# Layer 0's neighbour sums made of matmuls of 64 rows into two banks, added on VectorE, and each block's product moved to a later visit

### What is the reference?

```python
h0 = maximum(layernorm(x), 0)              # x: 6250 x 128; 206250 edges sorted by destination
def mean_agg(h):                           # mean over a node's incoming edges
    return segment_sum(h[src], dst, n) / maximum(count(dst), 1)
def sage(h, Wl, bl, Wr):
    return mean_agg(h) @ Wl.T + bl + h @ Wr.T
h = relu(batch_norm(sage(h0, Wl0, bl0, Wr0), gamma0, beta0))    # 128 -> 256
h = relu(batch_norm(sage(h, Wl1, bl1, Wr1), gamma1, beta1))     # 256 -> 256
out = x + log_softmax(sage(h, Wl2, bl2, Wr2))                   # 256 -> 128
```

### What was edited?

Each sum matmul becomes two, one over rows 0 to 63 of the tile and one over rows 64 to 127, into banks 2 and 3 of the same visit; both banks are thus used in every visit. VectorE copies one bank, adds the other and then scales. The 98 pairs lie in steps 1 to 12 instead of 0 to 12, and wait at step 1 until VectorE has added the halves of the block before. A block's product is made in step 0 of the visit three after its own (the last but one at step 5 of the closing visit) instead of step 4 of the visit two after.

```diff
--- before.py
+++ after.py
@@ -166,7 +166,7 @@
 
     def swept(layer, u):
 
-        return NB + sbase[layer] + u + 1
+        return 2 * NB + sbase[layer] + u + 1
 
     def places(layer, u):
 
@@ -215,6 +215,11 @@
             o += dense_lin[layer].get(t, []) + lin_at[layer].get(t, [])
         lins.append(o)
         assert sorted(lins[layer]) == list(range(NB)), lins[layer]
+
+
+
+    made0 = {(b + 3, 0): b for b in range(NB - 2)}
+    made0[NB, 5] = NB - 2
 
     def products(layer, t):
 
@@ -381,9 +386,6 @@
         tables = [None] + [nc.dram_tensor(f"table{k}", [N, rowf[k]], F16).ap() for k in (1, 2)]
         table_dmas = 16 * 5
         sum_bank, turned_bank = [None, 0, 5], [None, 1, 6]
-
-        def agg_bank0(c):
-            return (2, 3)[c % 2]
 
         def agg_banks(layer, u):
 
@@ -645,7 +647,7 @@
                         n = step_groups(i)
                         act.wait_ge(t_cells, 2 * t + 2)
                         if i == 0 and c >= 2:
-                            act.wait_ge(t_agg, c - 1)
+                            act.wait_ge(t_agg, 2 * (c - 1))
                             act.wait_ge(d_store[c % 2], 16 * (c // 2))
                         act.copy(blk[c % 2][:, :, :].rearrange("p a (d g) -> p a d g", d=GD)[:, :, :, GPS * i:GPS * i + n],
                                  cells[t % 2][:, :, 0:n * NA].rearrange("p d (g a) -> p a d g", g=n)).then_inc(a_cells, 1)
@@ -684,8 +686,8 @@
                         act_group_count((t - TG - 8) // 3)
                     if t in ln_at and ln_at[t] in act_groups:
                         act_relu(ln_at[t])
-                    if c >= 2 and i == 6:
-                        b = c - 2
+                    b = made0.get((c, i - 2))
+                    if b is not None:
                         act.wait_ge(t_lin, b + 1)
                         if b == 0:
                             act.wait_ge(p_lo, len(act_groups))
@@ -875,6 +877,19 @@
                 ins = dve.tensor_tensor(o[:, 0:q, :, :], iota2[:, 0:w, :].unsqueeze(1).to_broadcast((P, q, w, 2)),
                                         place.unsqueeze(2).to_broadcast((P, q, w, 2)), ALU.is_equal)
             ins.then_inc(v_hot, 1)
+
+        def dve_mean0(c, own):
+
+            mean = agm[:, c % 2, 0, :].rearrange("p (g d) -> p g d", d=GD)
+            first, last = (bank[2 + h][:, 0:BD].rearrange("p (d g) -> p g d", d=GD) for h in range(2))
+            dve.wait_ge(t_agg, 2 * (c + 1))
+            dve.tensor_copy(mean, first).then_inc(v_own, 1)
+            dve.wait_ge(v_own, own.up())
+            dve.tensor_tensor(mean, last, mean, ALU.add).then_inc(v_halves, 1)
+            dve.wait_ge(v_halves, c + 1)
+            dve.wait_ge(d_rcb[c % 2], 16 * (c // 2 + 1))
+            dve.scalar_tensor_tensor(mean, mean, 1.0 / S0, rcb[:, c % 2, :].rearrange("p (g d) -> p g d", d=GD), ALU.mult,
+                                     ALU.mult).then_inc(v_mean, 1)
 
         def dve_mean(v, banks, scale, sums_no, col=0):
 
@@ -1085,9 +1100,10 @@
                     elif what == "count":
                         dve_count(q, own)
                     if c >= 2 and i == 2:
-                        dve_mean(c - 2, [agg_bank0(c - 2)], 1.0 / S0, c - 1)
-                    if c >= 2 and i == 11:
-                        dve_stats(0, c - 2)
+                        dve_mean0(c - 2, own)
+                    b = made0.get((c, i - 6))
+                    if b is not None:
+                        dve_stats(0, b)
                     if c == NB and i == 2:
                         heads = [c0 for c0, _ in batches]
                         dve.wait_ge(v_count, len(batches))
@@ -1129,7 +1145,7 @@
                     elif (c, i) == (NB, 6):
                         dve.wait_ge(t_isp, 2)
                         dve.tensor_copy(isp[:, :], bank[4][:, P:P + 1]).then_inc(v_isp, 1)
-            dve_mean(NB - 1, [agg_bank0(NB - 1)], 1.0 / S0, NB)
+            dve_mean0(NB - 1, own)
             dve.wait_ge(t_tot, 1)
             dve.tensor_scalar(cut[:, 0:1], bank[6][:, 0:1], float(E), None, ALU.is_equal).then_inc(v_own, 1)
             dve.wait_ge(v_own, own.up())
@@ -1174,11 +1190,15 @@
                     if g == n - 1:
                         ins.then_inc(t_cells, 1)
 
-        def pe_agg(s, view, m, a, part, b):
+        def pe_agg(c, a, part):
 
             r = P if a < FULL else LAST
-            return pe.matmul(bank[b][:, 0:BD], view[0:r, a, part, m * P:m * P + P], blk[s][0:r, a, :],
-                             start=(a, part) == (0, 0), stop=(a, part) == (FULL, 1))
+            for h in range(2):
+                rows = slice(HE * h, min(HE * h + HE, r))
+                ins = pe.matmul(bank[2 + h][:, 0:BD], small[rows, a, part, :], blk[c % 2][rows, a, :],
+                                start=(a, part) == (0, 0), stop=(a, part) == (FULL, 1))
+                if (a, part) == (FULL, 1):
+                    ins.then_inc(t_agg, 1)
 
         def pe_linear0(c):
 
@@ -1270,20 +1290,18 @@
                     elif what == "ends":
                         pe_ends(q, 1 + sum(w == "turn" and k < t for k, (w, _, _) in chores.items()))
                     if c >= 1:
-                        if i == 0:
+                        if i == 1:
                             pe.wait_ge(a_cells, NST * c)
-                            if c >= 3:
-                                pe.wait_ge(v_mean, c - 2)
-                        upto = len(work) * (i + 1) // NST
+                            if c >= 2:
+                                pe.wait_ge(v_halves, c - 1)
+                        upto = len(work) * i // (NST - 1)
                         for a, part in work[done:upto]:
                             if c == 1:
                                 parts_here(pe, group_of[a])
-                            ins = pe_agg((c - 1) % 2, small, 0, a, part, agg_bank0(c - 1))
+                            pe_agg(c - 1, a, part)
                         done = upto
-                        if i == NST - 1:
-                            ins.then_inc(t_agg, 1)
-                    if c >= 2 and i == 4:
-                        b = c - 2
+                    b = made0.get((c, i))
+                    if b is not None:
                         pe.wait_ge(v_mean, b + 1)
                         pe.wait_ge(a_h0, min(c - 1, NG))
                         pe.wait_ge(v_wr0, 1)
@@ -1293,8 +1311,8 @@
                     if 1 <= c <= NG and i == 10:
                         a0, n, r = groups[c - 1]
                         parts_here(pe, c - 1)
-                        if c >= 2:
-                            pe.wait_ge(a_z, 2 * (c - 1))
+                        if c >= 3:
+                            pe.wait_ge(a_z, 2 * (c - 2))
                         for a in range(a0, a0 + n):
                             ins = pe.transpose(bank[7][:, P * (a - a0):P * (a - a0) + r], X[0:r, a, :], ident[0:r, 0:r])
                         ins.then_inc(t_h0, 1)
```

More of the change, by code:

```diff
@@ L361, in gnn_program @@
             sem(n) for n in ("v_lnvar", "v_scales", "v_norm", "v_hi", "v_lo", "v_wr0", "v_mean", "v_stats"))
-        v_spr, v_sums, v_isp, v_tot, v_flag, v_aggr, v_bn, v_lo1, v_lo2, v_z1, v_z2, v_dd, v_fin, v_own = (
-            sem(n) for n in ("v_spr", "v_sums", "v_isp", "v_tot", "v_flag", "v_aggr", "v_bn", "v_lo1", "v_lo2",
+        v_spr, v_sums, v_isp, v_tot, v_flag, v_aggr, v_bn, v_halves, v_lo1, v_lo2, v_z1, v_z2, v_dd, v_fin, v_own = (
+            sem(n) for n in ("v_spr", "v_sums", "v_isp", "v_tot", "v_flag", "v_aggr", "v_bn", "v_halves", "v_lo1", "v_lo2",
                              "v_z1", "v_z2", "v_dd", "v_fin", "v_own"))
```

### What does the profiler show before the change?

The page is one execution under the profiler, slowest core; times in us unless marked ns, Lnnn a source line. Parts: engine busy times, 40 slices in busy tenths (PEclk is TensorE's granted clock), DMA queues, the critical chain, the costliest instruction groups (busy, mean ns, idle before and its releaser), DMA issues.

```text
span 1448.5 us, 31226 instructions
## 1 busy us (share of the span) xinstructions
PE 1346.0 (93%) x13585; PEld 826.5 (57%) x13585; DVE 580.8 (40%) x1081; ACT 521.0 (36%) x848; POOL 566.5 (39%) x562
## 2 busy tenths in 40 slices
PE   1399999999998999999999999999999899999997
PEld 1277777777776777664444444444447654444445
DVE  6977777776869862121111111102111212221223
ACT  4887878788787783430000000000000420000001
POOL 3424140404132000005666666665661025666640
PEclk9999999999999999999999999999999999999999
DMA  5234554445454442446666666665652588898983
GB/s 165 98 148 156 198 197 179 158 150 209 186 205 179 146 162 88 165 138 214 224 221 215 229 226 206 226 229 192 222 186 79 163 303 309 302 322 321 323 301 98
DMA packets 91988, 291.14 MB, mean 201 GB/s; under 512 B 17538, under 2 KB 53012, under 8 KB 88612
## 3 DMA queue, kind: packets, MB, share of 16 engines
q1 hardware_dynamic: 63596, 228.73, 43.9%
q0 software_dynamic: 21824, 55.44, 12.2%
q10 hardware_dynamic: 6424, 4.88, 1.1%
HBM read 197.78 MB, written 91.22 MB: 200 GB/s over the span
## 4 chain that ended last, share of the span: by engine, by line
PE 78%; ACT 6%; DMA 5%; DVE 4%; issue 4%; POOL 3%; ACTq 0%; DVEq 0%; SPq 0%; POOLq 0%
PE bank L1603 28%; PE bank L1180 15%; PE cells L1603 12%; PE cells L1172 6%; PE bank L1848 3%; DMA hots<-table,src_i 2%; PE cells L1213 2%; PE cells L1669 2%; POOL hots L514 2%; ACT ring L650 2%; PE bank L1606 2%; ACT junk L598 2%; PE bank L1186 1%; PE bank L1188 1%; PE bank L2023 1%
## 5 line engine op out<-in xcount | busy, mean ns | idle before, releaser
L514 POOL DMA_INDIRECT hots<-table,src_i x444 | 420.5, 947 | 457.3 <-DMA table<-parts 220.1
L1603 PE MATMUL bank<-ring,parts 128*128 128x500 f16 x2058 | 461.8, 374 | 0.0
L650 ACT CAST ring<-cells 128x980 f16<-128x980 f32 (+1 forms) x325 | 338.2, 1058 | 103.4 <-PE cells L1172 96.3
L1180 PE MATMUL bank<-ring,parts 128*128 128x250 f16 (+1 forms) x2450 | 319.3, 272 | 2.7 <-ACT ring L650 2.3
L1603 PEld LDWEIGHTS bank<-ring,parts 128*128 128x128 f16 x2058 | 192.4, 96 | 225.0 <-issue 11.5
L875 DVE TENSOR_TENSOR hots<-iotas,tab 128x980 f16<-128x980 f16 (+3 forms) x262 | 245.2, 995 | 4.6 <-ACT tab L614 4.5
L1180 PEld LDWEIGHTS bank<-ring,parts 128*128 128x128 f16 (+1 forms) x2450 | 216.5, 98 | 35.2 <-ACT ring L650 3.1
L1603 PE MATMUL cells<-ring,parts 128*128 128x500 f16 (+1 forms) x980 | 217.5, 375 | 0.0
L721 ACT ACTIVATE agmg<-cells,isp 128x124 f32<-128x124 f32 x20 | 7.3, 365 | 473.7 <-PE cells L1222 473.7
L1603 PEld LDWEIGHTS cells<-ring,parts 128*128 128x128 f16 (+1 forms) x980 | 91.4, 96 | 114.0 <-issue 11.1
L1172 PE MATMUL cells<-hots 64*128 64x49 f16 x4670 | 106.0, 186 | 38.8 <-DVE hots L875 35.4
(11 more groups left out here) (209 smaller groups left out, 971.9 us busy)
## 6 DMA issues: line engine op xcount, KB each, us to landing
ring<-c_blocks SPq DMA_DIRECT2D x120, 750.0 KB, 6.3
c_blocks<-ring SPq DMA_DIRECT2D x25, 3062.5 KB, 10.7
ring<-c_blocks SPq DMA_DIRECT2D x40, 812.5 KB, 6.6
rcb<-rc_row SPq DMA_DIRECT2D x69, 125.0 KB, 8.5
hots<-table,src_i POOLq DMA_INDIRECT x444
Z<-in_x_dram SPq DMA_DIRECT2D x4, 768.0 KB, 5.9
table<-parts SPq DMA_DIRECT2D x2, 1536.0 KB
table<-parts ACTq DMA_DIRECT2D x2, 1536.0 KB
```

The lines of the kernel that those rows point to most:

```text
L514: pool.indirect_dma_start(out=got[layer][:, 5 * (r % NGOT) + i, :], out_offset=None, in_=tables[layer], in_offset=bass.IndirectOffsetOnAxi ...
L650: act.copy(blk[c % 2][:, :, :].rearrange("p a (d g) -> p a d g", d=GD)[:, :, :, GPS * i:GPS * i + n], cells[t % 2][:, :, 0:n * NA].rearran ...
L1180: return pe.matmul(bank[b][:, 0:BD], view[0:r, a, part, m * P:m * P + P], blk[s][0:r, a, :], start=(a, part) == (0, 0), stop=(a, part) == ...
L1603: ins = pe.matmul(bank[b][:, 0:2 * BD].rearrange("p (s d) -> p s d", s=2), lhs, ring[0:r, :, BD * a:BD * a + BD], start=(a, part) == (0, 0 ...
```

### What were the times without the change?

| | before |
|---|---|
| median of 3 runs | 1445.32 us (1442.02 to 1447.06) |
| profiled execution | 1450.31 us, span 1448.5 us |
| TensorE busy | 1346.0 us (93%) |
| VectorE, ScalarE busy | 580.8 us (40%), 521.0 us (36%) |
| sums of layer 0 (L1180), 2450 matmuls | 319.3 us, mean 272 ns |
| cells of layer 0 (L1172) from `hots`, 4670 matmuls | 106.0 us, mean 186 ns |
| casts of layer 0 (L650), 325 | 338.2 us, mean 1058 ns |

### What happened to the run time?

New time over old: 1.0256, so slower.

The kernel after takes 1483.06 us (median of 9 runs, 1479.34 to 1490.13), against 1446.75 us for the kernel before, measured beside it (10 runs). The ratio is 1.0256, with a 95% interval of 1.0234 to 1.0278: 2.6% slower. The profiled execution has a span of 1489.2 us, 40.7 us more than before.

The account below looks back on a forecast made before the run. TensorE was taken as the bound from 100 to 340 us, busy 230.86 of 240. Switches saved 24 x 12 x 0.13 us, 37 us, of which about 30 would arrive, giving 1415 us, range 1392 to 1437.

Parts of the forecast that it names:

- The halves run side by side: In the sums on TensorE, two 64-row halves on different rows and banks overlap, so a pair still costs about 0.10 us.
- The way to the slow side: In the sums, halves that do not overlap cost 255 us more, about 1700 us in all; slower had chance 0.13.
- The loss between sums and cells goes: On TensorE, 0.13 us lost per switch from 128-row sums to 64-row cells vanishes, 37 us over 24 visits x 12 switches.
- About 30 of these 37 us arrive: Over the whole kernel, about 30 us of the 37 us saved on TensorE's switches was expected to shorten the time.
- ScalarE as the coming limit: In steps that also carry its samples and rows, ScalarE, waiting 81.2 us for cells before, becomes the limit.
- VectorE's extra work, held to cost little: On VectorE, one more operation of about 0.4 us per visit; one set of sum banks should not stall TensorE.

### Why was the prediction wrong?

The prediction was 1415 us, in a range of 1392 to 1437, with a chance of 0.81 for faster; the kernel takes 1483.06 us, against 1446.75 before.

**The cause.** TensorE ran out of code. Its instructions come by DMA in packets of 16 KB, some 256 instructions each. Around the 3 MB store of a counted block, in most visits of layer 0 (a visit is the 13 steps on one block of destinations), no such packet starts for 8 to 12 us. Before, at most 454 TensorE instructions went by in such a pause. The change doubles the sums to 4900 matmuls with 4900 weight loads and makes each step shorter, so that up to 514 instructions go by in a pause, and TensorE stops in the middle of a run that waits for nothing in the program: 21 times in layer 0, 43.6 us, against twice and 1.9 us before. Every one of these stops lies at the same point of a count by 256 of TensorE's instructions, where a packet's worth ends, and each ends 2.2 to 2.8 us after a packet has started. A stop of 2 to 3.5 us is mostly followed by 3.4 us at half clock, of which there were 61.4 us instead of 3.4 until the last sum of layer 0. With the store cut into four pieces that leave room for the code, and nothing else altered, the changed kernel took 1444.5 us, 38.6 us less, and the gaps fell to 7.5 us. The same pieces made the old kernel slower, 1458.2 us against 1449.73 measured beside it.

On these refills the Trainium skill, "Runtime: NRT & Kernel Launch", section "Instruction fetch mechanics", says that code is refilled in blocks of 16 KiB, 256 instructions, while the current one runs, and that the cost is "mostly hidden". The size agrees with the trace (129 packets, 2.11 MB; 19 packets more for 4900 instructions more). That the cost is hidden does not hold for the changed kernel, with its 43.6 us.

**The halves run side by side: right, on thin evidence.** The prediction read that from the pace of the cells (the 64-row matmuls that count edges): 18 ns for 49 columns, against 20 for as many columns of whole rows. Halves that fully overlap would take some 10 (an estimate, half of the 20), so the rows hardly showed it. The result does: sixteen half matmuls span 1.02 to 1.03 us, what eight whole ones did. The way to the slow side that it named, halves that do not overlap and 1700 us, did not come about. The Trainium skill, "TensorE: Matmul & The Clock Gate", Part 3, section "The mechanism", has it that matmuls on different rows of the array run at the same time, and the trace agrees.

**The loss between sums and cells goes, 0.13 us a switch, 37 us in all: right in kind, too small in size.** A step of eight pairs takes 1.12 us instead of 1.33, so 0.21 us were saved, 60 us over 24 x 12 switches if nothing else had come in. That is the 0.21 us of idle weight loading that the old trace has ahead of the cells; the prediction took a smaller figure, a step of 1.33 us less its own price for the matmuls.

**About 30 of these 37 us arrive: this step failed.** Layer 0, from the first block's last cast to the last one's, took 521.9 us instead of 481.4. The prediction took off some 7 us, for VectorE's operation and for ScalarE as the coming limit. ScalarE was not the limit: it waited longer for the cells, 125.2 us from 100 to 580 us instead of 81.2. The prediction counted what the engines do and what they wait for in the program, and put at nothing that twice as many sum instructions also have to be fetched; that cost the 43.6 us of stops and the half clock after them. The rows for it were there: the DMA queue of instructions on the page (110 packets, 1.80 MB), the 3 MB store, which took 10.7 us to land, and the count of matmuls that the diff doubles.

**VectorE's extra work, held to cost little: right.** It was put at one operation of about 0.4 us per visit, and the diff has two, a copy and an add of 0.42 us each; but with its copy and add left out the changed kernel took 1485.32 us, as much as with them; TensorE waited for the add for 7.8 us in four places. With the store in pieces as well, leaving them out moved the time from 1444.5 to 1438.91 us, with intervals of the ratios that overlap.

**More instructions alone.** The old kernel with each sum cut into two of 125 columns, as many instructions more and nothing else of the change, took 1481.82 us. It shows the same stops inside runs, 15.2 us, at the same point of the count by 256, though its steps are also 0.05 us longer, some 15 us of its loss. So the number of instructions is enough to bring on stops, but shorter ones (1.8 us at most) and without more half clock. How much of the changed kernel's loss is the stops and how much the half clock after them was not separated.

**What stays open.** Free of most stops, the changed kernel still took 1444.5 us and not 1415. Its usual visits are down to 17 to 19 us from about 20, but every fourth or so takes 22 to 25.6. There the trace has VectorE idle for some 4 us ahead of an operation on gathered edges, and TensorE waiting for its tables. The gather that this operation waits for does land later beside the pieces, 4.6 us after its issue (median) against 2.5 in the old kernel, where the pieces make it 3.8; whether this makes up the long visits, and so most of the 29 us, was not tried.

### What carries over to other kernels?

A change that splits matmuls to use the array better also multiplies instructions. Where a long unrolled program runs beside large transfers, compare the instructions that go by during one transfer with what went by before, and look for idle time put down to issue in the middle of a run of one line: such a stop has no wait of the program behind it. A large store can be cut into pieces spread over the stretch, but in the kernel that did not need it this cost 0.65%.

### What did the runs show of the hardware?

- Around a store of 3 MB, 8 to 12 us went by between two packets of code in most visits, though code comes by another queue. TensorE went on for up to 514 instructions meanwhile, and then mostly stopped.
- The stops lay at one point of a count by 256 of TensorE's instructions: 21 of 21 in the changed kernel, 13 of 13 with sums of 125 columns, 11 of 11 with the store in pieces. In the changed kernel TensorE went on 2.2 to 2.8 us after a code packet had started.
- At 12 of the 13 stops of 2 to 3.5 us the granted clock fell to half (1.2 of 2.4 GHz), mostly for 3.4 us, in which 18 half matmuls spanned 2.08 us instead of 1.13. With sums of 125 columns, where the longest stop inside a run was 1.8 us, layer 0 had no more half clock than the old kernel (3.4 us until its last sum).
- Waits on a semaphore that had long been reached were not free on TensorE: two instructions of this kind ahead of each of 2450 sums cost 241 us, about 0.1 us a sum.
- From 128-row sums to 64-row cells, the weights came 0.21 us after the last load; between matmuls that all have 64 rows this idle time was gone.
